# Decoding four-bit weights in sixteen-bit halves, with the down products two places earlier

## The chip, the cores and the metric

The kernel runs on one core of one Trainium2 chip. A core has TensorE (matmuls, accumulating in PSUM), VectorE, ScalarE and GpSimd (elementwise work), and a queue of its own for each; SyncE's queue issues the DMAs here. In the profile they are PE (with PEld for the weight loads), DVE, ACT, POOL and SP. Each queue runs its instructions in the order in which they were written, and an instruction that waits on a semaphore holds up all that is queued behind it. The metric is the device time of one execution in microseconds, lower is better.

## The reference, cut to what matters

Cross-attention over 16 heads, with its residual, comes first. The change lies mostly in the feed-forward part behind it, whose three weight matrices arrive as four-bit codes with a scale for each block of 32:

```python
low = W_packed & 15
high = W_packed >> 4 & 15
idx = jnp.stack([low, high], axis=-1).reshape(N, -1)
vals = NVFP4_LUT[idx]          # 0, .5, 1, 1.5, 2, 3, 4, 6 and their negatives
vals = vals.reshape(N, K // block, block) * scales[:, :, None]
...
gate = jnp.einsum('th,nh->tn', xt, Wg)
up = jnp.einsum('th,nh->tn', xt, Wu)
gelu = jnp.tanh(0.7978845608028654 * (gate + 0.044715 * gate ** 3)) * gate * 0.5 + gate * 0.5
out = jnp.einsum('tn,hn->th', gelu * up, Wd)
```

There are 1600 tokens, a model width of 512 and an inner width of 4096.

## The kernel before

**Tiling.** All matmuls are made of float32 operands split in two parts, `_hi` and `_lo`: three passes (hi by hi, hi by lo, lo by hi) give one product. The inner width is cut into 16 blocks of 256, numbered `jt`. Block 0 is computed plainly and is mixed into the last units of the attention part. The other fifteen are computed with a scheme of seven products for two-by-two blocks of the weights and of the tokens. Each `jt` then has two *pairs*: `p = 2*(jt-1) + h`, with `h = 0` for the first half of the tokens and `h = 1` for the second, 30 pairs in all. Below, a pair with `h = 0` is called even and one with `h = 1` odd.

**TensorE's order in a pair** (`tensor_program`, lines 751 to 759). There are 14 products for gate and up (`at` = 0 to 13, line 716, six matmuls each) and 8 products for the down matrix (`down(q)`, written by `matmul3`, line 377, six matmuls each). The eight down products of pair `p` use what the activation of pair `p-1` gave. From the second pair on, one of them stands behind each of the products `at` = 5 to 12. In the first pair there are four, behind `at` = 5 to 8. `down(q)` waits for `inter_hi` and `inter_lo` of both of its blocks (`ih`, `il`), and for the second last `down_add`, since two PSUM banks are used in turn.

**The activation** of each pair has four blocks, `n` to `n+3`. ScalarE squares (line 927) and takes the tanh (931), VectorE does `argument` (1303), `gelu` (1308) and `gated` (1320), ScalarE rounds to `inter_hi` (763) and GpSimd computes `inter_lo` (1713). VectorE also adds the seven products together (`combine`, 1329) and adds each down product to the residual (`down_add`, 1341). The blocks `n+2` and `n+3` of a pair are finished at the start of the next one: there VectorE runs `gelu(n-2), argument(n-1), gated(n-2), gelu(n-1), gated(n-1)`, counted from the new pair's `n`, and GpSimd `inter_lo(n-2)` and `inter_lo(n-1)`. The first down product of a pair is released by `inter_lo(n-2)`.

**The decode.** Codes of one matrix and one `jt` lie in a tile of 128 x 512 int32, each holding one byte with two codes. `spread` and `joined` turn it on VectorE into a tile `value` of 512 int32 that holds two float16, one for each code, with four instructions:

```python
e.scalar_tensor_tensor(out=codes, in0=codes, scalar=12, in1=codes, op0=ALU.logical_shift_left,
                       op1=ALU.bitwise_or)                                           # 1280
e.tensor_scalar(both, codes, 0x00080008, 12, ALU.bitwise_and, ALU.logical_shift_left) # 1283
e.tensor_scalar(codes, codes, 0x00070007, 9, ALU.bitwise_and, ALU.logical_shift_left) # 1289
e.tensor_tensor(both, both, codes, ALU.bitwise_or)                                   # 1291
```

GpSimd multiplies each half (a *piece*, six for each `jt`) by its scales (`decode_scaled`, line 1654) into `stage` or `wide`, builds the sums of blocks (`weight_sums`, 1673 to 1678) and the low parts (`block_lo` 1684, `down_lo` 1666). ScalarE writes the high parts (`block_hi`, `down_hi`). VectorE decodes gate and up of `jt+1` in the even pair, between its first four `down_add`, and down in the odd one (`coming_codes`). GpSimd scales and sums gate and up in the even pair, between `inter_lo(n)` and `inter_lo(n+1)`. In the odd pair it runs `block_lo`, `decode_scaled` of down, and `down_lo`.

**Between attention and the seven-product scheme** the token sums are built from rows of `spill_x2T`, which SyncE loads in four steps, `load_raw(h, r)`. Each step after the first waits until VectorE's `token_lo` has freed the buffers (`tl`). `token_sums(0)` and `(1)` run on VectorE, the two for `h = 1` on GpSimd behind `rebuild`. SyncE issues in this order: `load_raw(0,0), (0,1), (1,0)`, `load_codes(2)`, `load_raw(1,1)`, and `load_codes` waits for `decode_scaled` of the codes before it.

Of the kernel before, what the change touches and what calls it, by code (L numbers as in the profile page):

```python
# [173 lines left out]
def build(nc, d):  # L174
    with ExitStack() as ctx:
# [82 lines left out]
        value = [tensor(f, "value0", [P, 4 * P], I32)]  # L258
# [3 lines left out]
        value.append(tensor(f, "value1", [P, 4 * P], I32))  # L262
# [53 lines left out]

        def decoded(n):

            return value[0 if n < 2 else (n + 1) % 2]
# [53 lines left out]
        def tensor_program(e):  # L373
# [724 lines left out]
        def vector_program(e):  # L1098
# [172 lines left out]
            def spread(jt, k):  # L1271
                n = 3 * jt + k
                codes, both = packed[k][:, :], decoded(n)[:, :]
                e.wait_ge(S[f"d_c{k}"], 32 * (jt + 1))
                if n == 0:
                    e.wait_ge(S["qss"], 4 * NQ)
                    e.wait_ge(S["d_x1o"], 16 * (NG - 1))
                if n > 0:
                    e.wait_ge(S["scaled"], max(2, 2 * n - 2))
                e.scalar_tensor_tensor(out=codes, in0=codes, scalar=12, in1=codes, op0=ALU.logical_shift_left,  # L1280
                                       op1=ALU.bitwise_or).then_inc(S["dec"], 1)
                e.wait_ge(S["dec"], 4 * n + 1)
                e.tensor_scalar(both, codes, 0x00080008, 12, ALU.bitwise_and, ALU.logical_shift_left).then_inc(S["dec"], 1)

            def joined(jt, k):
                n = 3 * jt + k
                codes, both = packed[k][:, :], decoded(n)[:, :]
                e.wait_ge(S["dec"], 4 * n + 2)
                e.tensor_scalar(codes, codes, 0x00070007, 9, ALU.bitwise_and, ALU.logical_shift_left).then_inc(S["dec"], 1)
                e.wait_ge(S["dec"], 4 * n + 3)  # L1290
                e.tensor_tensor(both, both, codes, ALU.bitwise_or).then_inc(S["dec"], 1)

            def decode(jt, k):
                spread(jt, k)
                joined(jt, k)
# [65 lines left out]
            for u in range(UNITS - 1):  # L1361
# [44 lines left out]
                if u == UNITS - 3:  # L1406
                    decode(0, 1)
# [18 lines left out]
                if u == UNITS - 5:  # L1426
                    decode(0, 0)
# [86 lines left out]
            for p in range(PAIRS):  # L1514
# [11 lines left out]
                if p == 0:  # L1526
                    decode(1, 2)
# [641 lines left out]
```

## Time and profile before

| | us |
|---|---|
| median of 3 runs | 2029.56 (2027.27 to 2030.02) |
| the profiled execution, its own time | 2030.02 |
| its span from first to last instruction | 2028.2 |
| PE busy | 1965.3 |
| DVE busy | 1603.5 |
| POOL busy | 1166.8 |
| ACT busy | 1008.6 |

Times in the rows are microseconds from the span's start. "Busy" of an engine counts its instructions. A bracket behind a row, as `[0.89 <-ACT gate_sums_hi L763]`, says how long the engine had been idle before the instruction and which instruction released it. A row with `x42` has merged 42 instructions of the same kind.

### The profile page before, as it was taken

What the parts mean: (1) busy time and instruction counts of PE and PEld (TensorE: products, weight loads), DVE (VectorE), ACT (ScalarE), POOL (GpSimd) and SP (SyncE); (2) the same over time, 40 slices, a digit from 0 to 9 for tenths busy, and PEclk for the clock granted to TensorE, in tenths of its full rate; (3) what the DMA queues carried; (4) which work ended last, traced back from release to release, by engine and by line L of the source; (5) the groups of instructions that cost most, each with busy time, mean ns of one, the idle gap of its engine ahead of it and who ended that gap; (6) DMA issues with size and microseconds to landing.
All of it is one profiled execution on the core that took longest, in us unless ns stands there. A gap on an engine that the chain in (4) does not pass through costs nothing.

```text
span 2028.2 us, 34290 instructions
## 1 busy us (share of the span) xinstructions
PE 1965.3 (97%) x11480; PEld 1891.6 (93%) x11480; DVE 1603.5 (79%) x3046; ACT 1008.6 (50%) x2344; POOL 1166.8 (58%) x1323
## 2 busy tenths in 40 slices
PE   6999999999999999999999998689999999999998
PEld 5899899999999999999999998689999999999998
DVE  6777777788878788877777877878888888888875
ACT  4555455555555555555555542434444444444442
POOL 6766565533344333444333334888788888888771
PEclk9999999999999999999999999799999999999999
DMA  6434444332333323333323323211111111101101
GB/s 186 134 110 157 139 134 132 116 116 88 122 109 96 131 92 102 117 110 106 106 88 111 116 98 100 66 35 32 32 32 32 32 37 38 32 32 32 32 1 66
DMA packets 93500, 174.58 MB, mean 86 GB/s; under 512 B 13248, under 2 KB 49744, under 8 KB 91280
## 3 DMA queue, kind: packets, MB, share of 16 engines
q1 hardware_dynamic: 93328, 172.39, 26.2%
q8 instruction: 95, 1.56, 0.3%
q14 instruction: 77, 0.63, 0.1%
HBM read 139.00 MB, written 33.36 MB: 85 GB/s over the span
## 4 chain that ended last, share of the span: by engine, by line
PE 90%; DVE 4%; POOL 3%; ACT 1%; issue 1%; DMA 1%; SPq 0%; POOLq 0%; ACTq 0%; DVEq 0%
PE psum L377 44%; PE psum L716 21%; PE psum L410 6%; PE psum L457 3%; PE psum L442 3%; PE psum L434 3%; PE psum L463 3%; PE psum L458 3%; PE psum L507 2%; PE psum L473 1%; DVE kaT_lo L1100 0%; DMA raw<-spill_x2T 0%; DVE work L1206 0%; DMA xb<-in_x 0%; PE psum L478 0%
## 5 line engine op out<-in xcount | busy, mean ns | idle before, releaser
L1100 DVE TENSOR_TENSOR kaT_lo<-psum,kaT_hi 128x488 fp32r<-128x488 f32 (+2 forms) x384 | 216.1, 613 | 51.8 <-ACT kaT_hi L763 51.8
L823 ACT ACTIVATE work<-psum,stats,q_rstd 100x361 f32<-100x361 f32 x256 | 163.5, 650 | 185.6 <-DVE stats L1197 185.6
L377 PE MATMUL psum<-wk,ctxT_hi 128*122 128x512 f32 x768 | 242.9, 398 | 3.1 <-DVE wk L1100 3.1
L1713 POOL TENSOR_TENSOR inter_lo<-g,inter_hi 128x400 fp32r<-128x400 f32 x128 | 141.0, 1107 | 140.1 <-ACT inter_hi L763 139.2
L763 ACT CAST kaT_hi<-psum 128x488 fp32r<-128x488 f32 (+2 forms) x384 | 178.8, 540 | 74.9 <-PE psum L442 73.2
L1578 POOL TENSOR_SCALAR k_ss<-k_ss 122x4 f32<-122x4 f32 x192 | 37.1, 193 | 298.5 <-DVE k_ss L1156 297.7
L1580 POOL TENSOR_TENSOR k_ss<-k_ss,power 122x4 f32<-122x4 f32 x192 | 193.8, 1009 | 16.0
L1187 DVE TENSOR_REDUCE stats<-psum 100x2 f32<-100x722 f32 x128 | 115.8, 904 | 106.6 <-PE psum L410 106.6
L377 PE MATMUL psum<-inter_hi,down_hi 128*128 128x400 f32 x512 | 176.8, 345 | 8.2 <-ACT inter_hi L763 8.2
L377 PE MATMUL psum<-inter_lo,down_hi 128*128 128x400 f32 x512 | 176.1, 344 | 0.0
L377 PE MATMUL psum<-inter_hi,down_lo 128*128 128x400 f32 x512 | 175.9, 344 | 0.0
L377 PEld LDWEIGHTS psum<-wk,ctxT_hi 128*122 128x122 f32 x768 | 140.3, 184 | 35.1 <-issue 3.4
L1341 DVE SCALAR_TENSOR_TENSOR ysum<-psum,ysum 128x400 f32<-128x400 f32 x192 | 108.0, 565 | 59.7 <-PE psum L377 59.6
L1593 POOL TENSOR_TENSOR q_sqs_lo<-q_sq,q_sqs_hi 128x400 fp32r<-128x400 f32 x60 | 62.9, 1049 | 157.4 <-ACT q_sqs_hi L763 157.3
L377 PE MATMUL psum<-xlnT_hi,head_w 128*128 128x400 f32 x512 | 150.0, 354 | 3.0 <-DVE xlnT_lo L1100 1.8
L377 PE MATMUL psum<-wk,ctxT_lo 128*122 128x512 f32 x384 | 152.1, 396 | 0.0
L377 PE MATMUL psum<-oT_hi,head_w 128*128 128x400 f32 x496 | 146.1, 356 | 2.6 <-POOL head_w L1624 2.6
L763 ACT CAST yT_hi<-psum 128x400 fp32r<-128x400 f32 x128 | 63.1, 493 | 158.8 <-PE psum L463 158.8
L457 PE MATMUL psum<-kaT_hi,ctxN_hi 122*128 122x400 f32 (+1 forms) x384 | 134.9, 351 | 4.5 <-DVE kaT_lo L1100 4.5
L458 PE MATMUL psum<-kaT_hi,ctxN_lo 122*128 122x400 f32 (+1 forms) x384 | 132.0, 344 | 0.0
L1163 DVE TENSOR_TENSOR work<-psum,k_ss 122x512 f32<-122x512 f32 x192 | 125.5, 680 | 4.0 <-POOL k_ss L1580 3.9
L1156 DVE TENSOR_REDUCE k_ss<-k_sq 122x4 f32<-122x512 f32 x192 | 125.1, 679 | 4.4
(240 smaller groups left out, 6232.6 us busy)
## 6 DMA issues: line engine op xcount, KB each, us to landing
head_w<-spill_sq SPq DMA_DIRECT2D x48, 512.0 KB, 3.5
head_w<-spill_so SPq DMA_DIRECT2D x46, 512.0 KB, 3.8
wk<-spill_sk SPq DMA_DIRECT2D x12, 1024.0 KB, 5.5
wv<-spill_sv SPq DMA_DIRECT2D x48, 256.0 KB, 2.8
spill_sq<-head_w SPq DMA_DIRECT2D x16, 512.0 KB, 3.0
spill_so<-head_w SPq DMA_DIRECT2D x16, 512.0 KB, 3.0
wk_raw<-in_ctxT SPq DMA_DIRECT2D x12, 361.0 KB, 4.0
head_raw<-in_Wq SPq DMA_DIRECT2D x16, 256.0 KB, 3.6
```

The lines of the kernel that those rows point to most:

```text
L377: last = e.matmul(out, a_, b_, start=i == 0, stop=i == len(passes) - 1)
L410: last = e.matmul(bank[3 + h][0:SQ, 0:SCOLS], qT[quad % 2][h][q_][:, qs], kT[k_][:, h, 0:SCOLS], start=term == 0, stop=term == 2)
L457: e.matmul(out, nh[0:n, t, cs], aT[0][0:n, t, :], start=t == 0, stop=False)
L458: e.matmul(out, nl[0:n, t, cs], aT[0][0:n, t, :], start=False, stop=False)
L716: last = e.matmul(into, a_, b_, start=n == 0 and i in (0, 1, 3), stop=n == len(terms) - 1, skip_group_check=True)
L763: e.copy(dst, src).then_inc(S[sem], 1)
L823: e.activation(attn[h][:, 0:SKV], bank[3 + h][0:SQ, 0:SKV], ACT.Exp, bias=st[:, h:h + 1], scale=rq[:, i * QH + h:i * QH + h + 1], accum_ou ...
L1100: e.tensor_tensor(dst, src, high.bitcast(F32), ALU.subtract).then_inc(S[sem], 1)
L1156: e.tensor_reduce(k_ss[u % 2][:, cols(t, QH)], k_sq[(3 * u + t) % 2][:, :].rearrange("p (h d) -> p h d", h=QH), AX_X, ALU.add).then_inc(S[ ...
L1163: e.tensor_tensor(khat[:, t, :].rearrange("p (h d) -> p h d", h=QH), bank[t][0:KP, :].rearrange("p (h d) -> p h d", h=QH), k_ss[u % 2][:, ...
L1580: e.tensor_tensor(c, c, power[0:KP, :], ALU.pow).then_inc(S["krs"], 1)
L1713: e.tensor_tensor(il[:, :], gact[n % 3][:, :], ih[:, :].bitcast(F32), ALU.subtract).then_inc(S["il"], 1)
```

## The change

The decode works on a piece, that is on one code of each byte, instead of on both at once. It reads the low 16-bit half of each int32 code (every second int16), takes the sign bit into `value` and the three bits of the magnitude into a new tile `mag`, and joins the two: three instructions a piece, six for each matrix and `jt` in place of four. Both tiles are 512 int16 wide. `value` remains a ring of two, but of two pieces instead of two pairs of pieces: `decode(piece)` now waits until GpSimd has scaled piece `piece - 2`. GpSimd reads `value` without a stride. The codes are no longer overwritten.

VectorE's decodes are placed anew: pieces 0 to 3 in four units of the attention part, 4 and 5 together, 6 to 9 around the first token sums, 10 and 11 in the first pair, then four pieces of `jt+1` in each even pair and two in each odd one. The down products of each pair stand two places earlier on TensorE, and each pair's `down_add` one place earlier among VectorE's work. SyncE issues all four `load_raw` before `load_codes(2)`.

```diff
@@ tensor_program
-                    if p == 0 and 5 <= at < 9:
-                        down(12 + at - 5)
-                    elif p > 0 and 5 <= at < 13:
-                        down(8 + 8 * p + at - 5)
+                    if p == 0 and 3 <= at < 7:
+                        down(12 + at - 3)
+                    elif p > 0 and 3 <= at < 11:
+                        down(8 + 8 * p + at - 3)
@@ vector_program
+            def decode(piece):
+                jt, k, nibble = piece // PIECES, piece % PIECES // 2, piece % 2
+                dec, base = S["dec"], 3 * piece
+                codes = packed[k][:, :].bitcast(I16)[:, 0:8 * P:2]
                 e.wait_ge(S[f"d_c{k}"], 32 * (jt + 1))
+                if piece > 0:
+                    e.wait_ge(dec, base)
+                val = value[piece % 2]
...
+                if piece > 1:
+                    e.wait_ge(S["scaled"], piece - 1)
+                e.tensor_scalar(val[:, :], codes, 8 << 4 * nibble, 12 - 4 * nibble, ALU.bitwise_and,
+                                ALU.logical_shift_left).then_inc(dec, 1)
+                e.tensor_scalar(mag[:, :], codes, 7 << 4 * nibble, 9 - 4 * nibble, ALU.bitwise_and,
+                                ALU.logical_shift_left).then_inc(dec, 1)
+                e.wait_ge(dec, base + 2)
+                e.tensor_tensor(val[:, :], val[:, :], mag[:, :], ALU.bitwise_or).then_inc(dec, 1)
@@ vector_program, before the pairs
             for q in range(4):
                 down_add(q)
-            decode(1, 0)
+            decode(PIECES)
             for q in range(4, 8):
                 down_add(q)
-            decode(1, 1)
+            decode(PIECES + 1)
             token_sums(0)
             argument(6)
+            decode(PIECES + 2)
             for j in range(4):
                 token_lo(0, 0, j)
             gelu(6)
             gated(6)
+            decode(PIECES + 3)
             token_sums(1)
@@ vector_program, the pairs
                 argument(n)
-                if p == 0:
-                    decode(1, 2)
+                down_add(q if p > 0 else 12)
                 gelu(n)
                 gated(n)
-                down_add(q if p > 0 else 12)
-                coming_codes(p, 0)
                 down_add(q + 1 if p > 0 else 13)
-                coming_codes(p, 1)
-                down_add(q + 2 if p > 0 else 14)
                 if p == 0:
+                    decode(PIECES + 4)
+                    decode(PIECES + 5)
                     for j in range(4):
                         token_lo(1, 0, j)
-                coming_codes(p, 2)
+                coming_piece(p, 0)
+                down_add(q + 2 if p > 0 else 14)
+                coming_piece(p, 1)
                 down_add(q + 3 if p > 0 else 15)
-                coming_codes(p, 3)
+                coming_piece(p, 2)
+                if p > 0:
+                    down_add(q + 4)
+                coming_piece(p, 3)
                 combine(p, 0, 1)
...
@@ gpsimd_program
-                val, by = decoded(piece // 2)[:, :].bitcast(F16)[:, nibble:8 * P:2], scale[k][:, :]
+                val, by = value[piece % 2][:, :].bitcast(F16), scale[k][:, :]
@@ sync_program
-            load_raw(0, 0)
-            load_raw(0, 1)
-            load_raw(1, 0)
-            load_codes(2)
-            load_raw(1, 1)
-            for jt in range(3, JT):
+            for h in range(2):
+                for r in range(2):
+                    load_raw(h, r)
+            for jt in range(2, JT):
                 load_codes(jt)
```

## Rows read from the trace of the kernel before

**Rows 1.** The profile's page, busy time by engine.
```profile
PE 1965.3 (97%) x11480; PEld 1891.6 (93%) x11480; DVE 1603.5 (79%) x3046; ACT 1008.6 (50%) x2344; POOL 1166.8 (58%) x1323
```

**Rows 2.** Busy time by stretch: stretch, length, PE, PEld, DVE, ACT, POOL, clock, DMA.
```profile
1260.00:1345.00 85.00, 56.17 (x253) 53.97 (x252) 61.90 (x88) 34.23 (x82) 73.58 (x73) 0.82 0.19 57
...
1869.69:1893.61 23.92, 23.92 (x133) 23.92 (x133) 22.16 (x36) 9.98 (x23) 18.90 (x19) 1.00 0.12 36
1893.61:1917.52 23.91, 23.91 (x133) 23.91 (x133) 18.12 (x30) 12.38 (x30) 20.12 (x21) 1.00 0.10 31
```

**Rows 3.** The chain of waits from 1886 to 1926: start, length, work.
```profile
1892.52 7.63 PE psum L716 x42
1900.14 1.09 PE psum L377 x6
...
1916.42 7.63 PE psum L716 x42
1924.05 1.09 PE psum L377 x6
```

**Rows 4.** Timeline of TensorE, the first matmul of product 4 of an even pair.
```profile
1921.72 0.34 PE L716 MATMUL psum<-tT_hi,gate_sums_hi 128*128 128x400 f32 x1
```

**Rows 5.** Timeline of GpSimd around the starts of an odd and an even pair.
```profile
1896.77 2.14 POOL L1713 TENSOR_TENSOR inter_lo<-g,inter_hi 128x400 fp32r<-128x400 f32 x2 [1.07 <-ACT inter_hi L763]
...
1918.77 0.74 POOL L1684 TENSOR_TENSOR gate_sums_lo<-gate_stage_sums,gate_sums_hi 128x256 fp32r<-128x256 f32 x1 [0.89 <-ACT gate_sums_hi L763]
...
1921.91 2.07 POOL L1713 TENSOR_TENSOR inter_lo<-g,inter_hi 128x400 fp32r<-128x400 f32 x2
```

**Rows 6.** Timeline of VectorE, the two decodes of an even pair.
```profile
1877.91 0.68 DVE L1280 SCALAR_TENSOR_TENSOR gate_packed<-gate_packed 128x512 int32<-128x512 int32 x1
1878.63 1.16 DVE L1283 TENSOR_SCALAR value<-gate_packed 128x512 int32<-128x512 int32 x1
...
1880.19 0.41 DVE L1289 TENSOR_SCALAR gate_packed<-gate_packed 128x512 int32<-128x512 int32 x1
1880.64 0.69 DVE L1291 TENSOR_TENSOR value<-value,gate_packed 128x512 int32<-128x512 int32 x1
...
1882.23 1.03 DVE L1280 SCALAR_TENSOR_TENSOR up_packed<-up_packed 128x512 int32<-128x512 int32 x1
1883.29 1.40 DVE L1283 TENSOR_SCALAR value<-up_packed 128x512 int32<-128x512 int32 x1
...
1885.10 0.48 DVE L1289 TENSOR_SCALAR up_packed<-up_packed 128x512 int32<-128x512 int32 x1
1885.61 1.11 DVE L1291 TENSOR_TENSOR value<-value,up_packed 128x512 int32<-128x512 int32 x1
```

**Rows 7.** TensorE's waits from 1240 to 1345: total, times, longest.
```profile
PE psum L716 <- POOL gate_lo L1684: 10.8, 1, 10.8
PE psum L716 <- DVE g L1308: 5.6, 1, 5.6
...
PE psum L716 <- DVE gate_kept L1329: 4.3, 1, 4.3
```

**Rows 8.** Timeline of SyncE's queue, the last load of raw tokens.
```profile
1296.08 0.93 SPq L1882 DMA_DIRECT2D raw<-spill_x2T  x2
```

**Rows 9.** Timeline of GpSimd in the first pair.
```profile
1301.33 1.05 POOL L1697 TENSOR_TENSOR raw<-raw 128x400 f32<-128x400 f32 x1 [3.87 <-DMA raw<-spill_x2T]
...
1306.14 3.16 POOL L1654 TENSOR_TENSOR gate_stage<-value,gate_scale 128x512 f32<-128x512 f16 x2
```

**Rows 10.** Timeline of VectorE, in the first and the last pair.
```profile
1292.25 1.65 DVE L1100 TENSOR_TENSOR xT_lo<-raw,xT_hi 128x400 fp32r<-128x400 f32 x1
...
1299.21 0.57 DVE L1329 TENSOR_TENSOR gate_kept<-psum,gate_kept 128x400 f32<-128x400 f32 x1
...
2012.18 0.57 DVE L1341 SCALAR_TENSOR_TENSOR ysum<-psum,ysum 128x400 f32<-128x400 f32 x1 [0.57 <-PE psum L377]
```

**Rows 11.** Timeline of TensorE, the first of the last eight down products.
```profile
2016.13 0.42 PE L377 MATMUL psum<-inter_hi,down_hi 128*128 128x400 f32 x1 [2.96 <-ACT inter_hi L763]
```

More of the change, by code:

```diff
@@ L257, in build @@
         xT = [pair(f, "xT0", [P, DC, CT])]
-        value = [tensor(f, "value0", [P, 4 * P], I32)]
+        mag = tensor(f, "mag", [P, 4 * P], I16)
+        value = [tensor(f, f"value{i}", [P, 4 * P], I16) for i in range(2)]
         wide = [tensor(f, f"wide{i}", [P, 4 * P]) for i in range(2)]
@@ L1269, in vector_program @@
             query_variance(0, 1, 7)
-            def spread(jt, k):
-                n = 3 * jt + k
-                codes, both = packed[k][:, :], decoded(n)[:, :]
+            def decode(piece):
+                jt, k, nibble = piece // PIECES, piece % PIECES // 2, piece % 2
+                dec, base = S["dec"], 3 * piece
+                codes = packed[k][:, :].bitcast(I16)[:, 0:8 * P:2]
                 e.wait_ge(S[f"d_c{k}"], 32 * (jt + 1))
-                if n == 0:
+                if piece > 0:
+                    e.wait_ge(dec, base)
+                val = value[piece % 2]
+                if piece == 0:
                     e.wait_ge(S["qss"], 4 * NQ)
                     e.wait_ge(S["d_x1o"], 16 * (NG - 1))
[L1278 to L1295, printed above, removed]
+                if piece > 1:
[6 more added lines that the diff above has]
+                e.tensor_tensor(val[:, :], val[:, :], mag[:, :], ALU.bitwise_or).then_inc(dec, 1)
             def split_x(ch):
@@ L1405, in vector_program @@
                     query_lo(quad + 1, i, 7)
-                if u == UNITS - 3:
-                    decode(0, 1)
+                if u in (UNITS - 3, UNITS - 2):
+                    decode(1 if u == UNITS - 3 else 3)
                 attended(u, 0)
@@ L1426, in vector_program @@
                 if u == UNITS - 5:
-                    decode(0, 0)
+                    decode(0)
                 elif u == UNITS - 4:
                     split_x(0)
+                elif u == UNITS - 3:
+                    decode(2)
                 if norm2_at(u) is not None:
@@ L1458, in vector_program @@
                 value_lo(quad, h, LAST_BANKS[h])
-            decode(0, 2)
+            decode(4)
+            decode(5)
             gelu(2)
@@ L1505, in vector_program, with coming_piece @@
                 down_add(q)
-            def coming_codes(p, part):
+            def coming_piece(p, d):
                 jt, h = p // 2 + 1, p % 2
-                if jt + 1 < JT and h == 0:
-                    (spread, joined)[part % 2](jt + 1, part // 2)
-                elif jt + 1 < JT and part < 2:
-                    (spread, joined)[part](jt + 1, 2)
+                if jt + 1 < JT and d < (4, 2)[h]:
+                    decode(PIECES * (jt + 1) + 4 * h + d)
             for p in range(PAIRS):
@@ L1546, in vector_program @@
                 if p > 0:
-                    down_add(q + 5)
+                    down_add(q + 6)
                 gelu(n + 1)
@@ L1551, in vector_program @@
                 if p > 0:
-                    down_add(q + 6)
+                    down_add(q + 7)
                 if p == 0:
@@ L1557, in vector_program @@
                 combine(p, 1, 2)
-                if p > 0:
-                    down_add(q + 7)
             n = block_index(PAIRS, 0)
@@ L1638, in decode_scaled @@
                 jt, k, nibble = piece // PIECES, piece % PIECES // 2, piece % 2
-                e.wait_ge(S["dec"], 4 * (piece // 2) + 4)
-                val, by = decoded(piece // 2)[:, :].bitcast(F16)[:, nibble:8 * P:2], scale[k][:, :]
+                e.wait_ge(S["dec"], 3 * piece + 3)
+                val, by = value[piece % 2][:, :].bitcast(F16), scale[k][:, :]
                 if jt > 0 and k < 2:
```

7 lines of the change are left out of this document (2 added, 5 removed).

## The prediction

> **What bounds the kernel now.** I read the page first. TensorE is busy for 1965.3 of 2028.2 us [rows 1], so a change on another engine can only matter where TensorE waits, or where it is made to wait. Then the busy time by stretch. From 1260 to 1345, around the first pairs, TensorE is busy for 56.17 of 85.00 us at a mean clock of 0.82, and GpSimd for 73.58 [rows 2]: 28.8 us of waiting, the largest pieces of it 10.8, 5.6 and 4.3 us long [rows 7]. In the steady pairs behind it TensorE is busy for the whole 23.92 us of a pair, and the others have little to spare: VectorE 1.76 us in an even pair and 5.8 in an odd one, GpSimd 5.0 and 3.8 [rows 2]. So I ask two things: does the change shorten the waits of the first pairs, and does it leave the steady pairs without one? The chain of waits gives TensorE's order in a steady pair: 42 matmuls of gate and up in a row (product 13 of one pair and 0 to 5 of the next, 7.63 us, 1.09 a product), then down products and products by turns [rows 3]. The timeline of GpSimd says when the first down product can go [rows 5].
>
> **The down products.** This is the part of the change on the path. The first down product of a pair moves from behind product 5 to behind product 3, which is 2 x 1.09 = 2.18 us earlier. In the even pair that begins at 1916.42 + 1.09 = 1917.51 it starts now where the chain has 1924.05 [rows 3]. Behind product 3 its place is where product 4 starts now, 1921.72 [rows 4]. It needs `inter_lo(n-2)`, the first of two that GpSimd runs from 1921.91 in 2.07 us, so it is done at 1922.94 [rows 5]. Now that is 1.1 us in time; in the new place it is 1922.94 - 1921.72 = 1.2 us late, and TensorE waits. Nothing covers this, as TensorE's queue is in order and products 4 to 13 stand behind the wait.
>
> Can GpSimd be earlier? Before these two it had no idle time but 0.89 us for `gate_sums_hi`, ahead of 1918.77 [rows 5]. So the date is set by its own work of the odd pair, which starts when VectorE's `gated(n)` lets `inter_lo(n)` go. The change removes none of it. Its six decode instructions beside GpSimd's `block_lo` in place of four may slow these a little: I add 0.1 us, 0 to 0.7. That is 1.3 us at each border from an odd to an even pair. There are 14 with this load ahead of them (`jt` 1 to 14): 14 x 1.3 = **18.2 us**, with bounds 14 x 0.65 = 9 (if the shorter join slowed GpSimd less than now) and 14 x 1.9 = 27.
>
> At the border from even to odd the same sum gives nearly nothing: the pair begins at 1892.52 + 1.09 = 1893.61, the new place is 4 x 1.09 later at 1897.97 (0.15 less for the loading of weights ahead), and `inter_lo(n-2)` ends at 1896.77 + 1.07 = 1897.84 [rows 3, 5]. But here GpSimd had been idle for 1.07 us [rows 5]. VectorE sets the date, and its load grows, as follows.
>
> **The decode.** Now gate takes 0.68 + 1.16 + 0.41 + 0.69 = 2.94 and up 1.03 + 1.40 + 0.48 + 1.11 = 4.02 us, 6.96 in an even pair [rows 6]. The same kind of instruction takes 0.41 us when GpSimd leaves it alone and up to 1.40 beside it. New are four pieces of two `tensor_scalar` and one `tensor_tensor`, twelve instructions in place of eight. No 16-bit form of them stands in the trace. Bounds: from below 12 x 0.41 = 4.9 us (all as the fastest row); from above 12 x the mean of the four of up, 1.0, = 12.1. I take each as 0.41 plus a third of a microsecond of waiting for GpSimd, the mean excess of the eight rows over 0.41, 0.68, 0.41, 0.69 being (6.96 - 4.38) / 8 = 0.32: 12 x 0.74 = 8.9 us. That is 1.9 more than now. One `down_add` (0.57, 0.5 net of overlap) goes from the end of the pair to the front, and VectorE's idle 1.76 us takes up part of the rest [rows 2, 10]. What is left of 1.9 - 0.5 = 1.4 us is between 0 and 0.8 at the next first down product; I take 0.35. 13 such borders: **4.6 us** (0 to 10, and to 24 if the decode took the 11 to 12 of the upper bound).
>
> The Trainium skill, "VectorE: DVE Perf Modes", section "The perf-mode tier table (the rule you actually need)", has `tensor_tensor` twice as fast on two-byte operands as on four-byte ones, and its section "Side-by-side: where the cycles go for N=2048 bf16" a fixed cost of about 150 cycles in each instruction. The first would take the join from 0.69 to about 0.42 us, the second speaks against cutting one instruction of 512 elements into two: as an estimate from that page 4 more fixed costs make 0.6 us in an even pair. Both lie inside the bounds above.
>
> **The first token sums and the first pair.** `decode` of pieces 6 and 7 is six instructions instead of eight ahead of `token_sums(0)`, but piece 8 is put between `argument(6)` and `token_lo`, so the second load of raw tokens starts some 0.7 us earlier and TensorE's wait of 10.8 us [rows 7] ends as much earlier: -0.7, 0 to -2.
>
> SyncE now issues the last `load_raw` behind `load_codes(2)`, at 1296.08 [rows 8]; GpSimd then stands idle until its data is there at 1301.33 [rows 9]. In the new order it needs only `token_lo`, whose last instruction ends at 1292.25 + 1.65 = 1293.9 [rows 10], some 2 us earlier with the shift. So the data lands near 1292 + 5.25 = 1297.2, **4 us earlier**, and `token_sums(1)` is over at 1297.2 + (1306.14 - 1301.33) = 1302.0 instead of 1306.1 [rows 9].
>
> Against this stands the ring of two pieces. Piece 14 (up of `jt` 2) must wait until GpSimd has scaled piece 12, and that stands behind `rebuild(1)` and `token_sums(1)`: 1302.0 + 1.3 to 1.6 = 1303.3. Now the corresponding wait is for pieces scaled before `rebuild(1)`. VectorE stands with pieces 14 and 15 (2 x 1.3 to 2.4 us) ahead of `combine(0, 1)`, so that runs at about 1308 instead of 1299.21 [rows 10], and TensorE's product 12 with it: a wait of 13 us where 4.3 was [rows 7]. Behind it, however, TensorE now waits 5.6 us anyhow for `gelu` [rows 7] and then for `inter_lo(n-2)`; these become shorter, as GpSimd is done earlier. Following the instructions one by one, with the durations of now, the first down product of pair 1 starts at about 1323, as now, but with two products fewer behind it (2.2 us). I book **+2 us**, -4 to +5: the clock after the longer waits may fall otherwise than now (0.82 over the stretch [rows 2]).
>
> **The rest.** In the attention part the three instructions of a piece stand where four were, and one more decode comes to a unit that had none; TensorE is full there but for single waits: 0, -1 to +1. GpSimd's multiply reads without a stride: the trace has only the strided one, 3.16 us for two [rows 9], so I take no change; half a microsecond less or more in a pair would lie inside the bounds above. At the end, the `down_add` of 2012.18 no longer stands between the last `combine` and `gelu`, which frees 0.5 of the 2.96 us that TensorE waits before its last eight products [rows 10, 11]: -0.4.
>
> **The sum** against the profiled execution, 2030.0: 18.2 + 4.6 + 2.0 - 0.4 = +24.4, 2054.4; the start's -0.7 is in the +2. The median of the runs lies 0.5 under the profiled execution. I say 2054.
>
> **The rivals.**
> *The waits of the first pairs go and none comes after* (faster). The place is the last load of raw tokens: the 4 us there and 0.7 before it reach TensorE, and GpSimd gets through an odd pair 1.2 us faster than now. It decides from the point where GpSimd's date no longer lies behind the new place, 1.2 us sooner than now. For it: GpSimd's idle 3.87 us are a real wait [rows 9]. Against it: the wait for piece 12, and that nothing of GpSimd's own work in an odd pair falls away. 2030.0 - 4.7 - 0.4 = 2025. Chance 0.11.
> *The change does little* (within 0.2%, 4 us): the steady waits are half as large or fewer and the first pairs pay for them: 9 - 5 - 0.4 = +4, 2033. Chance 0.07.
> *VectorE becomes the bound.* If a strided 16-bit `tensor_scalar` loses the fast form (0.69 instead of 0.41), the decode takes 10 us or more in an even pair, 3 more than now. Then `inter_lo(n-2)` is late by 1.8 at the even to odd border: 13 x 1.85 + 14 x 1.1 + 2 = +41, 2071. The skill's section "What auto-detection actually checks" of the same page asks only for an SBUF source and destination of even size for the two-port form, step two included, which speaks against this. Chance 0.12.
> *My forecast*, one late `inter_lo` in every second pair and a small one between: 0.70, by itself 2042 to 2066.
>
> **Range and chances.** 2031 to 2070 leaves out most of the first rival, half of the second and part of the third, 0.2 in all. A difference of 0.2%, 4 us, is about what can be told from none here. Faster 0.11, same 0.07, slower 0.82.
>
> **What would show it.** TensorE's waits in the changed kernel have a row "psum L377 <- inter_lo" (or `inter_hi`, if put down to the one next to it), some 14 to 27 times, near 1.2 us each, and a pair of pairs takes 49.5 us instead of 47.8. GpSimd's wait for raw tokens is gone, VectorE has one long wait for `gate_stage` of GpSimd, and TensorE one of over 10 us ahead of product 12 of the first pair. The decodes run in some 0.74 us an instruction. I am wrong if the first down product finds its `inter_lo` ready: if GpSimd is over with the odd pair's work 1.2 us earlier than now.

## The result, and the profile after

The changed kernel takes 2061.04 us (median of 4 runs, 2059.65 to 2061.61) against 2029.79 of the kernel before in the same session: the ratio is 1.0152, with a 95% interval of 1.0135 to 1.0170. It is 31 us slower. The forecast was 2054, 24 us slower, and the range held the time. The profiled execution took 2063.53 us (span 2061.7), 33.5 more than the profiled one of before.

In the new kernel the lines are: products 712 (716 before), down products 373 (377), decode 1280, 1282 and 1285, `argument` 1293, `gelu` 1298, `gated` 1310, `combine` 1319, `down_add` 1331, `inter_lo` 1706, `decode_scaled` 1647. First the page's busy times, to be held against [rows 1]:

```profile
PE 1972.7 (96%) x11480; PEld 1886.8 (92%) x11480; DVE 1654.6 (80%) x3142; ACT 1015.2 (49%) x2344; POOL 1137.8 (55%) x1323
```

VectorE has 51 us more work, GpSimd 29 less. TensorE's work is nearly the same, so the time is in its waits. The busy time by stretch (columns as in [rows 2]), for the first pairs, then one odd pair and the even pair behind it, each from its product 0 to the next pair's:

```profile
1262.00:1341.40 79.40, 46.92 (x223) 45.53 (x224) 61.34 (x86) 30.23 (x71) 64.28 (x67) 0.79 0.16 51
1871.47:1896.14 24.67, 24.15 (x134) 23.84 (x133) 20.74 (x34) 12.81 (x31) 18.59 (x19) 1.00 0.08 23
1896.14:1921.70 25.56, 24.42 (x134) 23.81 (x133) 22.79 (x38) 9.97 (x22) 18.51 (x21) 1.00 0.14 42
```

An odd pair takes 24.67 us and an even one 25.56, both with TensorE waiting, where [rows 2] had 23.92 us without a wait. VectorE is busy for 22.79 us of the even pair. TensorE's waits from 1345 to 2050 (total, times, longest):

```profile
PE psum L373 <- POOL inter_lo L1706: 18.6, 26, 0.9
PE psum L373 <- DVE ysum L1331: 3.0, 13, 0.3
PE psum L373 <- ACT inter_hi L759: 2.5, 1, 2.5
```

`inter_lo` holds up TensorE 26 times, that is at nearly every border of two pairs, and 13 times a down product waits for `down_add`, a wait that the kernel before does not have in its steady pairs. TensorE's timeline shows these waits over two pairs:

```profile
1901.59 0.42 PE L373 MATMUL psum<-inter_hi,down_hi 128*128 128x400 f32 x1 [0.91 <-POOL inter_lo L1706]
...
1917.25 0.42 PE L373 MATMUL psum<-inter_hi,down_hi 128*128 128x400 f32 x1 [0.23 <-DVE ysum L1331]
...
1926.75 0.42 PE L373 MATMUL psum<-inter_hi,down_hi 128*128 128x400 f32 x1 [0.52 <-POOL inter_lo L1706]
...
1951.82 0.42 PE L373 MATMUL psum<-inter_hi,down_hi 128*128 128x400 f32 x1 [0.92 <-POOL inter_lo L1706]
```

From 1901.59 to 1951.82 are 50.23 us, against 47.83 in the kernel before (23.92 + 23.91 [rows 2]): 2.40 us lost in two pairs. A bracket counts a little less than a stall costs, since the weights of the first matmul behind one are loaded only then (the load starts at 1901.56, and the matmul takes 0.42 instead of 0.34 us). From the starts of the matmuls, which stand 0.18 apart when nothing waits, the border from odd to even costs 1.16 us (1901.59), the one from even to odd 0.80 (1926.75) and the wait for `down_add` in the even pair 0.44 (1917.25).

Divided at product 13 of the second pair (it starts at 1343.42 against 1342.34) and of the 28th (1995.50 against 1964.09), the difference of the two profiled spans, 33.5, is +1.1 us up to the second pair, +30.3 over the 26 pairs between, and +2.1 behind them. The 26 pairs have 13 x 2.40 = 31.2, less 0.8 because the first border among them costs 0.4 instead of 1.16.

VectorE's timeline in the even pair, where the first line is the first `down_add` of the pair, in its new place ahead of `gelu(n)`; then one piece of gate and the last of up:

```profile
1903.02 0.57 DVE L1331 SCALAR_TENSOR_TENSOR x1T<-psum,x1T 128x400 f32<-128x400 f32 x1 [1.23 <-PE psum L373]
1903.51 0.56 DVE L1298 SCALAR_TENSOR_TENSOR g<-g,psum 128x400 f32<-128x400 f32 x1
...
1905.69 0.95 DVE L1280 TENSOR_SCALAR value<-gate_packed 128x512 int16<-128x512 int16 x1
1906.57 0.41 DVE L1282 TENSOR_SCALAR mag<-gate_packed 128x512 int16<-128x512 int16 x1
1907.02 0.42 DVE L1285 TENSOR_TENSOR value<-value,mag 128x512 int16<-128x512 int16 x1
...
1913.48 0.48 DVE L1280 TENSOR_SCALAR value<-up_packed 128x512 int16<-128x512 int16 x1
1913.88 0.95 DVE L1282 TENSOR_SCALAR mag<-up_packed 128x512 int16<-128x512 int16 x1
1914.87 1.28 DVE L1285 TENSOR_TENSOR value<-value,mag 128x512 int16<-128x512 int16 x1
```

VectorE stands idle for 1.23 us until the down product is over, while `gelu(n)`, `gated(n)` and all decodes of the pair are queued behind. The twelve decode instructions of this pair take 9.37 us together (0.95, 0.41, 0.42, 1.11, 0.41, 0.43, 1.13, 0.96, 0.84, 0.48, 0.95, 1.28), 0.78 each, against 6.96 for the eight of before [rows 6]. GpSimd's timeline at the two borders says who sets the date of `inter_lo`:

```profile
1900.28 2.05 POOL L1706 TENSOR_TENSOR inter_lo<-g,inter_hi 128x400 fp32r<-128x400 f32 x2
...
1925.45 2.06 POOL L1706 TENSOR_TENSOR inter_lo<-g,inter_hi 128x400 fp32r<-128x400 f32 x2 [3.06 <-ACT inter_hi L759]
```

At 1900.28, odd to even, it begins without any idle time: GpSimd's own work sets the date, as in [rows 5]. At 1925.45, even to odd, GpSimd had been idle for 3.06 us (1.07 in [rows 5]): it is VectorE that is late.

In the first pair TensorE's longest waits from 1240 to 1345 are these, to be held against [rows 7]:

```profile
PE psum L712 <- DVE gate_kept L1319: 19.5, 1, 19.5
PE psum L712 <- POOL gate_lo L1677: 9.0, 1, 9.0
PE psum L712 <- DVE g L1298: 2.4, 1, 2.4
PE psum L373 <- POOL inter_lo L1706: 2.4, 1, 2.4
```

and VectorE's, GpSimd's and TensorE's timelines have:

```profile
1298.95 0.45 DVE L1280 TENSOR_SCALAR value<-gate_packed 128x512 int16<-128x512 int16 x1 [7.23 <-DMA gate_scale<-in_gate_scales]
...
1308.70 0.56 DVE L1319 TENSOR_TENSOR gate_kept<-psum,gate_kept 128x400 f32<-128x400 f32 x1
```

```profile
1294.79 1.02 POOL L1690 TENSOR_TENSOR raw<-raw 128x400 f32<-128x400 f32 x1 [0.97 <-DMA raw<-spill_x2T]
```

```profile
1323.34 0.42 PE L373 MATMUL psum<-inter_hi,down_hi 128*128 128x400 f32 x1 [2.38 <-POOL inter_lo L1706]
```

The raw tokens are there at 1294.8 instead of 1301.33 [rows 9]. `combine(0, 1)` runs at 1308.70 instead of 1299.21 [rows 10], and the first down product of the second pair starts at 1323.34 (1323.44 in the kernel before, where two more products are done by then). VectorE's long wait is not one for `gate_stage` but for the codes of `jt` 2 and their scales, 7.23 us, since their load is now issued behind the last raw tokens.

### The profile page after: what moved, and what is told of

It reads as the page before. It is cut to its first block, busy times and chain, and to the rows that moved or that the text cites. A ratio compares the mean times of both kernels' runs of the same rounds, so it can differ in the third digit from the quotient of the medians.

```text
span 2061.7 us, 34434 instructions
## 1 busy us (share of the span) xinstructions
PE 1972.7 (96%) x11480; PEld 1886.8 (92%) x11480; DVE 1654.6 (80%) x3142; ACT 1015.2 (49%) x2344; POOL 1137.8 (55%) x1323
## 4 chain that ended last, share of the span: by engine, by line
PE 73%; DVE 14%; POOL 5%; issue 5%; ACT 3%; DMA 1%; SPq 0%; DVEq 0%; ACTq 0%; POOLq 0%
PE psum L373 39%; PE psum L712 10%; PE psum L406 6%; PE psum L430 3%; PE psum L453 3%; PE psum L438 3%; PE psum L459 3%; PE psum L454 3%; DVE value L1280 3%; DVE mag L1282 2%; PE psum L503 2%; POOL inter_lo L1706 1%; DVE value L1285 1%; DVE g L1298 1%; DVE g L1293 1%
## 5 line engine op out<-in xcount | busy, mean ns | idle before, releaser
L1706 POOL TENSOR_TENSOR inter_lo<-g,inter_hi 128x400 fp32r<-128x400 f32 x128 | 135.3, 1066 | 188.0 <-ACT inter_hi L759 186.9
L373 PEld LDWEIGHTS psum<-inter_hi,down_hi 128*128 128x128 f32 x512 | 96.9, 189 | 39.7 <-issue 39.5
```

Source lines behind the costliest of these rows:

```text
L373: last = e.matmul(out, a_, b_, start=i == 0, stop=i == len(passes) - 1)
L1706: e.tensor_tensor(il[:, :], gact[n % 3][:, :], ih[:, :].bitcast(F32), ALU.subtract).then_inc(S["il"], 1)
```

## The experiments

Each ran beside the kernel before, and its ratio is to those runs. "Two pairs" is the time from a matmul to the same one two pairs on, in the steady part of the profile. The expectations of the first runs speak of two theories of the steady loss: A, that the early place of the down products makes it, and B, that VectorE's longer queue in the even pair does.

| run | median, us | ratio to before, 95% interval | two pairs, us |
|---|---|---|---|
| before | 2029.8 to 2031.7 | 1 | 47.83 |
| after | 2061.04 | 1.0152 (1.0135 to 1.0170) | 50.23 |
| e1_downs_early | 2058.51 | 1.0132 (1.0117 to 1.0147) | 49.75 |
| e1b_downs4 | 2036.01 | 1.0034 (1.0023 to 1.0046) | 48.26 |
| e8_before_downs_adds | 2057.02 | 1.0135 (1.0122 to 1.0148) | 49.64 |
| e5_pieces_only | 2044.88 | 1.0069 (1.0053 to 1.0086) | 48.70 |
| e2_after_downs_late | 2083.78 | 1.0258 (1.0243 to 1.0273) | 51.67 |
| e10_after_add_behind | 2054.30 | 1.0122 (1.0109 to 1.0135) | 49.66 |
| e7_after_downs4 | 2063.96 | 1.0162 (1.0147 to 1.0178) | 50.33 |
| e11_after_places4_add_behind | 2045.79 | 1.0078 (1.0063 to 1.0094) | 49.00 |
| e12_after_narrow | 2044.85 | 1.0070 (1.0053 to 1.0087) | 48.97 |
| e3_after_codes_first | 2060.65 | 1.0147 (1.0132 to 1.0162) | 50.21 |
| e9_after_pieces_behind | 2060.93 | 1.0149 (1.0134 to 1.0164) | 50.20 |
| e4_before_codes_split | 2028.90 | 0.9993 (0.9982 to 1.0003) | 47.83 |

**The down products alone.** The kernel before, with one edit:

```diff
-                    elif p > 0 and 5 <= at < 13:
-                        down(8 + 8 * p + at - 5)
+                    elif p > 0 and 3 <= at < 11:
+                        down(8 + 8 * p + at - 3)
```

(and the same for the first pair).

> The kernel before with one edit: TensorE's down products stand behind products 3 to 10 (3 to 6 in the first pair) instead of 5 to 12. Decode, VectorE's order and SyncE's order are those of before. Theory A (the place of the down products makes the steady loss: inter_lo comes late): a wait of 0.9 us or so (1.2 us of delay) at each of the 14 borders from an odd to an even pair and 0 to 0.3 at the others, so 2046 to 2051, and a pair of pairs takes 49.0 to 49.3 us. Theory B (the twelve decode instructions on VectorE make it): within 2 us of the kernel before.

It took 2058.51 us: the place of the down products alone costs 28 us, more than theory A gave it (2046 to 2051). But the wait is another. TensorE's timeline, in an odd pair:

```profile
1888.30 0.42 PE L377 MATMUL psum<-inter_hi,down_hi 128*128 128x400 f32 x1 [1.27 <-DVE ysum L1341]
```

Two PSUM banks are used in turn, so the last down product must wait for the `down_add` of two before, and that stands in VectorE's queue behind `argument(n+1)`. It costs 1.53 us in the odd pair and 0.35 in the even one. With TensorE held up there, `inter_lo` is in time at the border.

**One place instead of two** (`4 <= at < 12`):

> The kernel before, with the down products one place earlier instead of two, all else as before. Places theory: a product lasts 1.09 us, so each wait of the run with two places becomes 1.09 shorter: 1.53 us for the down_add in an odd pair becomes 0.4, the 0.36 in an even pair goes: 14 x 0.4 and 1 for the first pairs, 2037 (2033 to 2041). If the loss goes by the number of places, half of the 28 us: 2044.

2036.01, as the places theory had it: 0.43 us in two pairs are left. The loss does not go by the number of places but by what is over the slack. Half of the loss of two places would have been 14 us; it was 6.

**Both orders, the old decode.** As the first, with each `down_add` one place earlier from the second pair on:

```diff
+                if p > 0:
+                    down_add(q)
                 gelu(n)
                 gated(n)
-                down_add(q if p > 0 else 12)
+                down_add(q + 1 if p > 0 else 12)
...
```

> The kernel before, with the down products two places earlier on TensorE and, from the second pair on, each down_add one place earlier among VectorE's work, as the change has it; the decode stays the old one. The two orders of the change without its decode. Places theory: the down_add that held up the last down product of an odd pair (1.53 us in the run with the down products alone) is now in time, so only the border from an odd to an even pair costs, 1.16 us, 14 times, and a few tenths in the even pair where VectorE's down_add now stands ahead of gelu(n) and waits for the late down product: 2045 to 2052. Decode theory (the new decode is what makes the steady pairs slow): 2030 to 2036. If the new place of down_add costs by itself, as a wait ahead of gelu(n) in VectorE's queue: 2056 or more.

2057.02, where I had 2045 to 2052. The wait for `down_add` is gone, and `inter_lo` is late in its place, by 1.54 us at the border from odd to even and 0.23 at the other:

```profile
1895.41 0.42 PE L377 MATMUL psum<-inter_hi,down_hi 128*128 128x400 f32 x1 [1.31 <-POOL inter_lo L1713]
```

VectorE's timeline has, a little later, the wait ahead of `gelu(n)`:

```profile
1896.85 0.57 DVE L1341 SCALAR_TENSOR_TENSOR x1T<-psum,x1T 128x400 f32<-128x400 f32 x1 [1.22 <-PE psum L377]
```

So the two orders cost 27 us in either form, 1.8 to 1.9 us in two pairs. Moving `down_add` exchanged one wait for another.

**The decode alone.** The kernel before with the new decode, pieces in the places of `spread` and `joined`, all orders and loads as before. (In `decode`, `decode_scaled` and the tiles it is the change's diff.)

```diff
-                if jt + 1 < JT and h == 0:
-                    (spread, joined)[part % 2](jt + 1, part // 2)
-                elif jt + 1 < JT and part < 2:
-                    (spread, joined)[part](jt + 1, 2)
+                if jt + 1 < JT and part < (4, 2)[h]:
+                    decode(PIECES * (jt + 1) + 4 * h + part)
```

> The kernel before with the new decode alone (pieces, sixteen-bit halves, ring of two, also in the attention part and ahead of the first pair as in the changed kernel); TensorE's, SyncE's order and the place of down_add in the pairs are those of before, one piece behind each of the first four (odd pair: two) down_add. Theory A: no steady waits, since a first down product has 1.1 to 2.3 us in hand and the decode of an even pair costs 2.4 us more; 2027 to 2036, the rest by what the ring of two does in the first pair. Theory B: most of the loss, 2045 to 2060.

2044.88, where theory B began and theory A (2027 to 2036) did not reach: the decode costs 14 us by itself. 11 of them are 0.87 in two pairs, 13 times, as one wait for `down_add`; the rest lies in the first pairs and at the end:

```profile
1900.97 0.42 PE L373 MATMUL psum<-inter_hi,down_hi 128*128 128x400 f32 x1 [0.55 <-DVE ysum L1331]
```

The parts don't add up: 28 for the places, 14 for the decode, 31 for the whole change. In an in-order queue one wait covers another.

**The change without the early down products.**

```diff
-                    elif p > 0 and 3 <= at < 11:
-                        down(8 + 8 * p + at - 3)
+                    elif p > 0 and 5 <= at < 13:
+                        down(8 + 8 * p + at - 5)
```

> The changed kernel with one edit undone: TensorE's down products stand behind products 5 to 12 again. VectorE still has the first down_add ahead of gelu(n), so that gelu waits for the first down product, now 2.2 us later. Theory A: the waits for inter_lo all but vanish; 2030 to 2040, depending on how much the later gelu gives back. Theory B: the loss stays, 2055 to 2062.

Both expectations missed: 2083.78, slower than the change itself. TensorE now waits for products' banks to be freed:

```profile
1880.95 0.46 PE L712 MATMUL psum<-xT_hi,gate_hi 128*128 128x400 f32 x1 [0.76 <-DVE gate_kept L1319]
...
1887.85 0.45 PE L712 MATMUL psum<-xT_hi,gate_hi 128*128 128x400 f32 x1 [1.15 <-DVE g L1298]
...
1913.15 0.45 PE L712 MATMUL psum<-xT_hi,gate_hi 128*128 128x400 f32 x1 [1.12 <-DVE g L1298]
```

The first `down_add` ahead of `gelu(n)` waits for a down product that comes 2.2 us later, VectorE's whole chain moves back with it, and TensorE waits for `gelu` and `combine`: 3.84 us in two pairs. The place of the down products on TensorE and that of `down_add` on VectorE have to be chosen together.

**The first down_add behind gated(n).**

```diff
-                down_add(q if p > 0 else 12)
                 gelu(n)
                 gated(n)
+                down_add(q if p > 0 else 12)
```

> The changed kernel, with the first down_add of each pair behind gated(n) instead of ahead of gelu(n). In the changed kernel VectorE stands idle there for 1.23 us in an even pair, waiting for the first down product, with gelu(n), gated(n) and four pieces of decode behind it. Theory of the wait in VectorE's queue: this idle time is what makes the even pair late, so the border from even to odd falls from 1.24 us to 0.0 to 0.4, as I had predicted for it: 13 x 0.9 = 12 less than the changed kernel, 2049 (2046 to 2053). Rival, the longer decode alone makes it late: 2059 to 2062, no change.

2054.30, 6.7 us less than the change; I had expected 12. TensorE's timeline at the border from even to odd, then from odd to even:

```profile
1870.29 0.42 PE L373 MATMUL psum<-inter_hi,down_hi 128*128 128x400 f32 x1 [0.53 <-POOL inter_lo L1706]
...
1895.09 0.42 PE L373 MATMUL psum<-inter_hi,down_hi 128*128 128x400 f32 x1 [0.64 <-POOL inter_lo L1706]
```

By the starts of the matmuls these cost 0.77 and 0.88 us, and the wait for `down_add` 0.18. So 0.57 of the 2.40 us came from the wait ahead of `gelu(n)`, but the border from even to odd hardly moved (0.80 to 0.77): the wait ahead of `gelu(n)` is not needed for it. Of the 0.57, 0.28 came off the border from odd to even and 0.26 off the wait for `down_add`.

**Less decode.** The changed kernel, with the magnitude and the join of gate and up cut to 64 columns from `jt` 2 on. It leaves out that part of the decode, so it does not compute the same output; no other work is left out:

```diff
+                w = P // 2 if jt > 1 and k < 2 else 4 * P
-                e.tensor_scalar(mag[:, :], codes, ...
+                e.tensor_scalar(mag[:, 0:w], codes[:, 0:w], ...
...
-                e.tensor_tensor(val[:, :], val[:, :], mag[:, :], ALU.bitwise_or).then_inc(dec, 1)
+                e.tensor_tensor(val[:, 0:w], val[:, 0:w], mag[:, 0:w], ALU.bitwise_or).then_inc(dec, 1)
```

> The changed kernel, where for gate and up from jt 2 on the second and third instruction of each piece (the magnitude and the join) treat 64 of the 512 columns; the other weights keep their sign bit alone, so part of the decode is left out and no other work. It takes 4 us or more off VectorE's queue in each even pair (9.4 us of decode now, 7.0 in the kernel before) and nothing off the odd one; places and order stay. If VectorE's queue in the even pair makes the 0.80 us at the border from even to odd and the 0.44 us for a down_add, both go and the 1.16 us at the border from odd to even stay: 13 x 1.24 = 16 less than the changed kernel, 2045 (2042 to 2048). If the place of the first down_add makes them, by TensorE's late down product itself, the load changes nothing: 2059 to 2063. If shorter queues also bring the odd pair's start forward, so that the 1.16 us shrink too: 2030 to 2040.

2044.85, as the theory of VectorE's queue had it. TensorE's waits from 1345 to 2045, and in VectorE's timeline the first `down_add` of the even pair, two short instructions where GpSimd does little and two where it is busy:

```profile
PE psum L373 <- POOL inter_lo L1707: 13.2, 14, 1.0
PE psum L373 <- ACT inter_hi L759: 2.5, 1, 2.5
```

```profile
1887.49 0.58 DVE L1332 SCALAR_TENSOR_TENSOR x1T<-psum,x1T 128x400 f32<-128x400 f32 x1 [1.22 <-PE psum L373]
...
1891.04 0.18 DVE L1283 TENSOR_SCALAR mag<-gate_packed 128x64 int16<-128x64 int16 x1
1891.25 0.19 DVE L1286 TENSOR_TENSOR value<-value,mag 128x64 int16<-128x64 int16 x1
...
1897.21 0.72 DVE L1283 TENSOR_SCALAR mag<-up_packed 128x64 int16<-128x64 int16 x1
1897.97 1.09 DVE L1286 TENSOR_TENSOR value<-value,mag 128x64 int16<-128x64 int16 x1
```

14 waits of nearly 1 us at the border from odd to even are all that is left (1.14 us in two pairs), and both others are gone. VectorE's idle 1.22 us ahead of `gelu(n)` is still there, so it does not make those two by itself. Whether it adds to the 1.14 that are left, as the 0.28 of the run before suggest, was not tested. The decode of the even pair fell from 9.37 to 6.65 us, by 2.7 and not by the 4 I had expected of the size, but that is under the 6.96 of before, and enough.

**The change with places in between.**

> The changed kernel with the down products one place earlier than in the kernel before instead of two, and the first down_add of each pair behind gated(n); the new decode and all else as changed. The run that moved only that down_add has left, in two pairs, 0.88 us at the border from odd to even, 0.77 at the one from even to odd and 0.18 for a down_add. Places theory: one product, 1.09 us, takes all three away, and the steady pairs run at 47.83 us for two as before, in spite of the longer decode; what is left is the first pairs' 1 us less: 2027 to 2032. Rival, VectorE's queue is full in the even pair with the longer decode, and the wait only goes to another product: 2038 to 2048.

> As that run, but with the first down_add of each pair ahead of gelu(n), where the change has it. Theory of the wait in VectorE's queue: each place that the down products are later makes VectorE stand 1.09 us longer there (1.23 us with two places, idle in the changed kernel), so gelu and combine are late and TensorE waits for these instead of for inter_lo. The changed kernel has 2.40 us a pair of pairs, the one with the products at the old places 3.84; in between lies this one, if the two waits cross, with 1.5 to 2.5: 2050 to 2063. If only the date of the down products counts, as in the run above: 2027 to 2034.

Both have `4 <= at < 12`, and the first of them also has the first `down_add` behind `gated(n)`. They took 2045.79 and 2063.96: in the first it is the rival that came, in the second the theory of the wait in VectorE's queue, by a hair over its upper end. In the first TensorE waits for `inter_lo` still (0.4 us, put down to "issue") and early in the odd pair for the bank that `gelu` has to free (0.80):

```profile
1885.91 0.42 PE L373 MATMUL psum<-inter_hi,down_hi 128*128 128x400 f32 x1 [0.16 <-issue]
...
1907.33 0.46 PE L712 MATMUL psum<-xT_hi,gate_hi 128*128 128x400 f32 x1 [0.52 <-DVE g L1298]
```

With the new decode in the even pair no place of the down products that I tried has steady pairs without a wait; the same order with the old decode and nothing moved has none.

**The first pair.** Three runs change it alone. The changed kernel, with gate and up of `jt` 2 loaded ahead of the last raw tokens:

```diff
-            for h in range(2):
-                for r in range(2):
-                    load_raw(h, r)
+            load_raw(0, 0)
+            load_raw(0, 1)
+            load_raw(1, 0)
+            load_codes(2, (0, 1))
+            load_raw(1, 1)
+            load_codes(2, (2,))
```

> The changed kernel, but SyncE issues the gate and up codes of jt 2 ahead of the last raw load, and the down codes behind it. Theory C (in the first pair VectorE stands 7.2 us for those codes, which undoes the earlier raw load): the wait for the codes goes, VectorE next waits for GpSimd's scaling of piece 12 behind its token sums, and TensorE's product 12 of the first pair starts 3 to 4 us earlier: 2056 to 2059. Theory D (the first pair is bound by GpSimd anyhow): no change beyond 1 us.

The changed kernel, with pieces 14 and 15 decoded behind `gated(n+1)` in the first pair:

```diff
+                if p == 0:
+                    coming_piece(p, 2)
+                    coming_piece(p, 3)
```

> The changed kernel, with the two pieces of up of jt 2 in the first pair decoded behind gated(n+1) instead of ahead of combine(0,1). TensorE's wait of 19.5 us ahead of product 12 of the first pair should end some 5 us earlier, when VectorE has no decode ahead of that combine. If that wait is worth its time: 2055 to 2058. If the wait for gelu and for inter_lo behind it takes it up, as I said of the difference to the kernel before: 2059 to 2062, no change. If the late pieces make gate and up of jt 2 late in turn: 2063 to 2067.

And the kernel before, with the loads in the order of the first of these diffs:

> The kernel before, where SyncE issues the last load of raw tokens behind the gate and up codes of jt 2 but ahead of its down codes. Only the first pair changes: the raw tokens land up to 4 us earlier and GpSimd's wait of 3.87 us shrinks. If GpSimd's date reaches TensorE: 2026 to 2028. If the wait for gelu or the half clock takes it up: 2029 to 2031, no change.

2060.65, 2060.93 and 2028.90: none tells from no change. In the first the wait for the codes' load is gone, and the wait for the ring of pieces that I had predicted stands in its place, though short (VectorE's waits, 1285 to 1315):

```profile
DVE value L1280 <- POOL gate_stage L1647: 1.7, 1, 1.7
```

In the second TensorE's waits of 19.5 and 2.4 us became 14.0 and 7.0:

```profile
PE psum L712 <- DVE gate_kept L1319: 14.0, 1, 14.0
...
PE psum L712 <- DVE g L1298: 7.0, 1, 7.0
```

Product 12 starts 6.9 us earlier, the first down product of the second pair only 2.1 (1321.28). In the third the raw tokens are there 4.0 us earlier than in [rows 9]:

```profile
1297.29 1.54 POOL L1697 TENSOR_TENSOR raw<-raw 128x400 f32<-128x400 f32 x1 [0.37 <-DMA raw<-spill_x2T]
```

In this execution 3.0 us of it reached TensorE and stayed until its last eight products (2013.13 against 2016.13 [rows 11]), and were lost there: after the same wait the engine ran at half its clock (granted 0.50 from 2013.13 to 2017.50; 1.00 in the same stretch of the kernel before).

```profile
2013.13 0.67 PE L377 MATMUL psum<-inter_hi,down_hi 128*128 128x400 f32 x1 [2.96 <-ACT inter_hi L763]
```

Its 12 runs lie between 2023.98 and 2033.28, the 18 of before next to it between 2026.89 and 2032.21. It is the only one here that is not slower than the kernel before. Whether it is 1 us faster stays open, and no run beat the kernel before.

## Why the prediction came out right in sign and range, and where it missed

**The border from odd to even** (18.2 us, 14 x 1.3): right in place, cause and nearly in size. GpSimd's own work set the date, and the stall was 1.16 us thirteen times and 0.4 once, 15.5 in all, so 2.7 us too much was booked. The run with less decode has it alone: 1.14 us in two pairs, and 14.6 us in all. What I had not asked is what the same move does to the banks of the down products. With the old order of `down_add` that alone costs 1.53 us in an odd pair.

**The border from even to odd** (4.6 us, 13 x 0.35): this is the step that failed. I wrote that "what is left of 1.9 - 0.5 = 1.4 us is between 0 and 0.8 at the next first down product; I take 0.35". It was 0.80 there, and 0.44 more for a down product that waits for `down_add`: 1.24. That makes 13 x 1.24 = 16.1 us, outside the 0 to 10 given for this term and 11.6 more than booked. Two things are in it. The decode's load, 9.37 us against my 8.9, was nearly right (0.78 us an instruction against 0.74), and taking 2.7 us off it removes all of the 1.24. And the moved `down_add` was booked as a relief of 0.5 us, while it stands ahead of `gelu(n)` and waits for a down product that the change itself makes late: VectorE idles for 1.23 us. The run that moves it back gains 0.57 in two pairs. I had named what is queued behind TensorE's wait, but not what is queued behind this one.

**The decode's instructions.** The join runs in 0.42 us and the strided `tensor_scalar` in 0.41 where GpSimd leaves them alone, so the rival in which the stride loses the fast form did not come, and this row agrees with the Trainium skill, "VectorE: DVE Perf Modes", section "What auto-detection actually checks", which wants for the two-port form one source and a destination in SBUF, of even size. The estimate of about 0.42 us for the join, made from the Trainium skill, "VectorE: DVE Perf Modes", section "The perf-mode tier table (the rule you actually need)", is what this row shows too. But the mean over all twelve is 0.78, and that is what the sum needed. What the rival said of the consequence, `inter_lo` late at the border from even to odd, came in part, by way of the load and the idle time.

**The first token sums and the first pair** (+2.0): it was +1.1 in the profiled execution, near in size, but in part by another way than the one written down, so that much of the hit is luck. The first down product of the second pair started at 1323.34, as said, with two products fewer behind it (2.2 us). Of these TensorE made up 1.0 behind it, where it ran at the lower of its two clocks for a shorter time: after a wait of 2.4 us it was granted 0.92 on average from 1323.34 to 1343.42, in the kernel before, after a wait of 5.1 us, 0.85 from 1323.44 to 1342.34. The raw tokens landed early as said (1294.8, even 2.4 us before my 1297.2). `combine(0, 1)` ran at 1308.70, as said; TensorE waited 19.5 us for it and not 13, since it got there at 1289.8 instead of 1295.5, two of its waits before having become shorter. The reason for the late `combine` was another: the codes of `jt` 2 came late, not the ring. I had counted what `load_raw(1, 1)` gains by going first, and not what the load behind it loses. The runs on the first pair show that neither wait is worth its length, since the next one takes it up.

**GpSimd's multiply** was booked at no change. It took less time (below). At the border from even to odd this could not help directly, since GpSimd stood idle there for 3.06 us; what it did for the odd pair was not tested by itself.

**The end** (-0.4): TensorE's wait ahead of the last eight products fell from 2.96 [rows 11] to 2.46 us as said, but the engine came out of it at half its clock in this execution (granted 0.50 from 2048.15 to 2051.28, where the kernel before had 1.00 from 2016.13 on), and from there to the end of the span took 13.55 us instead of 12.07:

```profile
2048.15 0.67 PE L373 MATMUL psum<-inter_hi,down_hi 128*128 128x400 f32 x1 [2.46 <-ACT inter_hi L759]
```

Of the +2.1 us behind the 28th pair, 1.2 are one more border; the rest, +0.9, is this.

In sum: -2.7 for the first border, +11.6 for the second, -0.9 for the first pairs, +1.3 for the end, together +9.3, where the profiled execution (+33.5) missed the sum (+24.4) by 9.1. The range of 2031 to 2070 was wide enough to take in the missed term.

## What to carry to other kernels

Where TensorE is full, a product may move ahead only by as much as its latest input is early, and one should write down all of its inputs: the operand from GpSimd, and the bank that VectorE has to free. When an instruction that waits for TensorE moves up in VectorE's queue, its own wait moves up too, ahead of what feeds TensorE; such a move is booked with the idle time at its new place, not with its duration. Costs of single edits in a schedule of this kind don't add: 28 and 14 made 31 here, and undoing one of them alone made it 23 us worse.

## What the runs showed of the hardware that was not expected

A short instruction of VectorE is not short beside GpSimd. On 64 columns the magnitude and the join took 0.18 and 0.19 us where GpSimd was little busy, and 0.72 to 1.09 in the same pair beside its sums and its multiply; on 512 columns the same two took 0.41 and 0.42, and up to 1.28. The extra time hardly goes with the size, so cutting two of the three instructions of a piece to an eighth took away only 2.7 of 9.37 us.

GpSimd's multiply took less time on float16 values that lie side by side than on every second one, in most rows. The second product of `down` in an odd pair, in the changed kernel and in the run with the old decode and both orders:

```profile
1887.68 1.17 POOL L1647 TENSOR_TENSOR wide<-value,down_scale 128x512 f32<-128x512 f16 x1
```

```profile
1881.39 1.30 POOL L1654 TENSOR_TENSOR wide<-value,down_scale 128x512 f32<-128x512 f16 x1
```

1.17 against 1.30 us. The first product of `down` in the same pairs took 1.35 against 1.28, so it is not so in every row. The means over the whole program are 1.27 against 1.31 us for `down`, 1.18 against 1.51 for gate and 1.26 against 1.60 for up. What VectorE does beside these differs between the two kernels as well, so how much of it is the stride alone is not shown.
